# Three of seven FP4 threshold compares made as Sign activations on ScalarE

## The chip, the cores and the metric

The kernel runs on the eight cores of one Trainium2 chip, one batch row of 2048 tokens on each core; nothing passes between cores. The metric is the device time of the slowest core, in microseconds.

## The reference

Two layers, each `x = x + s * silu(ffn(xn))` with `xn = layernorm(x)` and `s` an attention of `xn`. The change lies in the first layer's feed-forward, in which inputs, weights and hidden values are rounded to FP4 in blocks of 16:

```python
_GRID = jnp.array([0.0, 0.5, 1.0, 1.5, 2.0, 3.0, 4.0, 6.0])
_MID = jnp.array([0.25, 0.75, 1.25, 1.75, 2.5, 3.5, 5.0])
def fp4_quant_dequant(x):
    xb = x.reshape(shape[:-1] + (shape[-1] // 16, 16))
    scale = jnp.max(jnp.abs(xb), axis=-1, keepdims=True) / 6.0
    scale = jnp.maximum(scale, 1e-12)
    xn = xb / scale
    idx = jnp.searchsorted(_MID, jnp.abs(xn))
    q = _GRID[idx] * jnp.sign(xn) * scale
    return q.reshape(shape)
def fp4_linear(x, w):
    return jnp.einsum('bsk,nk->bsn', fp4_quant_dequant(x), fp4_quant_dequant(w))
h = silu(fp4_linear(xn, w_gate)) * fp4_linear(xn, w_up)
ffn = fp4_linear(h, w_down)
```

Widths are 1024 (model) and 2816 (hidden). Second layer: a linear and a sliding-window attention, and a feed-forward with int8 weights; neither uses FP4.

## The kernel before, in words

The program runs four phases, one after the other, with a barrier between: `phase_l0f` (first layer's feed-forward), `phase_l0a`, `phase_l1f`, `phase_l1a`. The helper class `Em` collects each engine's instructions in the order in which they are written and puts a semaphore wait ahead of an instruction for whatever it must wait for (a tile that another instruction writes, or that one still reads). There is no scheduler: each engine keeps the order of the source.

`phase_l0f` has three stages.

- Weights: 22 tiles of the gate weight and 22 of the up weight (128 x 1024), then 24 tiles of the down weight (16 of 128 x 1024 and 8 of 128 x 768). Each tile is loaded by SP, quantized, transposed on TensorE (`emit_tp8`, L300) and copied out of PSUM by ScalarE (L307).
- Rows of x: 16 tiles of 128 x 1024 are loaded, normalized (`emit_ln`), quantized, transposed and copied.
- The loop over 16 row tiles and six groups of hidden columns (five of 512, one of 256): gate and up matmuls (L316 into `l0f_psab`), Silu on ScalarE (L412), the product on VectorE (L415), quantization, transposes (L300), a copy (L307), and the down matmuls (L316 into `l0f_psdn`). The next group's gate matmuls stand behind the down matmuls in TensorE's queue.

`emit_quant` (L222) cuts what it gets into slices of 512 columns (the last of 768 gives 256) and calls `_quant_slice` (L232) for each. There are 44 + 44 + 48 slices of weights, 32 of x, and 96 in the loop: 264, of which 24 are 256 wide. A slice takes the block maxima (L244) and their scales (L247 to L254), scales the input into z (L255), has ScalarE make y = |z| (L259) and its sign b4 (L261), and then finds the grid value on VectorE as a sum of seven compares:

```python
MID = [0.25, 0.75, 1.25, 1.75, 2.5, 3.5, 5.0]
WJ = [0.5, 0.5, 0.5, 0.5, 1.0, 1.0, 2.0]
    def cmp(dstb, j, eng="dve"):
        em.op(eng, lambda e: e.tensor_scalar(out=dstb, in0=y, scalar1=MID[j],
                                             scalar2=WJ[j], op0=ALU.is_gt,
                                             op1=ALU.mult),
              ins=[y], outs=[dstb])
```

`cmp` is L265 (f32 in, bf16 out), `add` is L271 (bf16), and the buffers b0 to b3 are used again and again. L287 multiplies by the block scale, L292 by the sign. The sums of slices, their buffers and their order are what the diff edits.

Of the kernel before, what the change touches and what calls it, by code (L numbers as in the profile page):

```python
# [231 lines left out]
def _quant_slice(em, src, dst, W, q, par):  # L232
    nb = W // 16
    o = par * 512
    ob = par * 32
    amax = q["amax"][:, ob:ob + nb]
    scaleb = q["scaleb"][:, ob:ob + nb]
    r = q["r"][:, ob:ob + nb]
    z = q["z"][:, o:o + W]
    y = q["y"][:, o:o + W]  # L240
    b0, b1, b2, b3, b4 = (q[k][:, o:o + W] for k in ("b0", "b1", "b2", "b3", "b4"))
    src3 = src.rearrange("p (f b) -> p f b", b=16)
    z3 = z.rearrange("p (f b) -> p f b", b=16)
# [26 lines left out]
    def add(dstb, a, bb, eng="dve"):  # L270
        em.op(eng, lambda e: e.tensor_tensor(out=dstb, in0=a, in1=bb, op=ALU.add),  # L271
              ins=[a, bb], outs=[dstb])

    cmp(b0, 0)
    cmp(b1, 1)
    add(b2, b0, b1)
    cmp(b0, 2)
    cmp(b1, 3)
    add(b3, b0, b1)
    cmp(b0, 4)  # L280
    cmp(b1, 5)
    add(b2, b2, b3)
    add(b3, b0, b1)
    cmp(b0, 6)
    add(b1, b3, b0)
    add(b0, b2, b1)
    em.op("dve", lambda e: e.tensor_tensor(  # L287
        out=b1.rearrange("p (f b) -> p f b", b=16),
        in0=b0.rearrange("p (f b) -> p f b", b=16),
        in1=scaleb.broadcast_to([P, nb, 16]), op=ALU.mult),  # L290
        ins=[b0, scaleb], outs=[b1])
    em.op("dve", lambda e: e.tensor_tensor(out=dst, in0=b1, in1=b4, op=ALU.mult),  # L292
          ins=[b1, b4], outs=[dst])
# [30 lines left out]
def phase_l0f(nc, em, es, dd, C):  # L324
# [9 lines left out]
    scrb = sb("scrb", [P, 2048], BF16)  # L334
    qs = {"z": sb("qz", [P, 1024]), "y": sb("qy", [P, 1024]),
          "amax": sb("qam", [P, 64]), "scaleb": sb("qsc", [P, 64]),
          "r": sb("qr", [P, 64])}
    for k in ("b0", "b1", "b2", "b3", "b4"):
        qs[k] = sb("q" + k, [P, 1024], BF16)
    stats = sb("stats", [P, 36])  # L340
# [887 lines left out]
def _consts():  # L1228
    iu, ju = np.triu_indices(16)
    a_map = np.array([16] + list(range(16)) + list(iu))  # L1230
    b_map = np.array([16] + [16] * 16 + list(ju))
    scale = np.array([1.0] + [1.0] * 16 +
                     [0.5 if i == j else 1.0 / math.sqrt(2.0)
                      for i, j in zip(iu, ju)])
    SL = np.zeros((17, 153), np.float32)
    SR = np.zeros((17, 153), np.float32)
    for f in range(153):
        SL[a_map[f], f] = 1.0
        SR[b_map[f], f] = 1.0
# [12 lines left out]
    jj = np.arange(256)[None, :]
    mwin = np.where((jj - ii >= 64) & (jj - ii <= 128), 0.0,
                    -1e30).astype(np.float32)
    mdiag = np.where(np.arange(128)[None, :] <= np.arange(128)[:, None],
                     0.0, -1e30).astype(np.float32)
    sq = (scale * scale).astype(np.float32)
    sq1 = np.zeros((128, 1), np.float32)
    sq1[0:128, 0] = sq[0:128]
    sq2 = np.zeros((128, 1), np.float32)  # L1260
    sq2[0:25, 0] = sq[128:153]
    return {"c17": c17.astype(BF), "cbf": cbf.astype(BF), "mwin": mwin,
            "mdiag": mdiag, "sq1": sq1, "sq2": sq2}


def _build(phase):
# [9 lines left out]
    if phase == "l0f":  # L1276
        din("x", [T, D]); din("wg", [I0, D]); din("wu", [I0, D])
        din("wd", [D, I0]); dout("g0", [T, D])
        din("cst_bf", [128, 384], BF16)
    elif phase == "l0a":  # L1280
        din("x", [T, D])
        for n in ("wqT", "wkT", "wvT", "woT"):
            din(n, [D, D])
        din("bqkv", [128, 24]); din("bvrep", [128, D]); din("borep", [128, D])
        din("g0", [T, D]); dout("x1", [T, D])
        din("cst_bf", [128, 384], BF16); din("cst_f32", [128, 256])
    elif phase == "l1f":
        din("x1", [T, D])
        din("wg1T", [D, I1], BF16); din("wu1T", [D, I1], BF16)
        din("wd1T", [I1, D], BF16)  # L1290
        dout("g1", [T, D]); din("cst_bf", [128, 384], BF16)
    elif phase == "l1a":
        din("x1", [T, D])
        for n in ("wq1", "wk1", "wv1"):
            din(n, [D, D])
        din("wout", [2 * D, D]); din("wqf", [128, 16]); din("wkf", [128, 16])
        din("normw_rep", [128, D]); din("g1", [T, D]); dout("y", [T, D])
        din("cst_bf", [128, 384], BF16); din("cst17", [32, 640], BF16)
        din("cst_f32", [128, 258])

    with ExitStack() as es:
        em = Em(nc)
        sems = {d: es.enter_context(nc.semaphore(d)) for d in em.domains}
        cb = es.enter_context(nc.sbuf_tensor("cstb_sb", [128, 384], BF16))
        em.dma("sp", cb[:], dm["cst_bf"])
        C = {"ident": cb[:, 0:128], "mtri": cb[:, 128:256],
             "ones_col": cb[:, 256:257]}
        if "cst_f32" in dm:
            w_cf = int(dm["cst_f32"].shape[1])
            cf = es.enter_context(nc.sbuf_tensor("cstf_sb", [128, w_cf], F32))  # L1310
            em.dma("sp", cf[:], dm["cst_f32"])
            C["mdiag"] = cf[:, 0:128]
            C["mwin"] = cf[:, 0:256]
            if w_cf >= 258:
                C["sq1"] = cf[:, 256:257]
                C["sq2"] = cf[0:32, 257:258]
        if "cst17" in dm:
            c17sb = es.enter_context(nc.sbuf_tensor("c17_sb", [32, 640], BF16))
            em.dma("sp", c17sb[:], dm["cst17"])
            C["c17"] = c17sb[:]  # L1320
        {"l0f": phase_l0f, "l0a": phase_l0a,
         "l1f": phase_l1f, "l1a": phase_l1a}[phase](nc, em, es, dm, C)
        em.barrier()
        block = es.enter_context(nc.Block())
        em.finalize(block, sems)
# [3 lines left out]
def _build_fused():  # L1329
# [18 lines left out]
    din("wout", [2 * D, D]); din("wqf", [128, 16]); din("wkf", [128, 16])  # L1348
    din("normw_rep", [128, D])
    din("cst_bf", [128, 384], BF16); din("cst17", [32, 640], BF16)  # L1350
    din("cst_f32", [128, 386])
    dint("g0", [T, D]); dint("x1", [T, D]); dint("g1", [T, D])
    dm["y"] = nc.dram_tensor("y", [T, D], F32, kind="ExternalOutput").ap()

    with ExitStack() as es:
        em = Em(nc)
        sems = {d: es.enter_context(nc.semaphore(d)) for d in em.domains}
        cb = es.enter_context(nc.sbuf_tensor("cstb_sb", [128, 384], BF16))
        cf = es.enter_context(nc.sbuf_tensor("cstf_sb", [128, 386], F32))
        c17sb = es.enter_context(nc.sbuf_tensor("c17_sb", [32, 640], BF16))  # L1360
        em.dma("sp", cb[:], dm["cst_bf"])
        em.dma("sp", cf[:], dm["cst_f32"])
# [1 line left out]
        C = {"ident": cb[:, 0:128], "mtri": cb[:, 128:256],  # L1364
             "ones_col": cb[:, 256:257], "mdiag": cf[:, 0:128],
             "mwin": cf[:, 128:384], "sq1": cf[:, 384:385],
             "sq2": cf[0:32, 385:386], "c17": c17sb[:]}
        d_l1 = dm
        with ExitStack() as es1:
            phase_l0f(nc, em, es1, dm, C)  # L1370
# [70 lines left out]
```

How the kernel before makes its waits and increments, by code:

```python
            def body(e):  # L142
                for it in self.items[stream]:
                    if it[0] == "w":
                        e.wait_ge(sems[it[1]], it[2])
                    else:
                        _, fn, dom, inc, tag = it
                        instr = fn(e)
                        instr.then_inc(sems[dom], inc)
```

## Time and profile before

| what | us |
|---|---|
| two runs, median | 11138.51 (11104.71 and 11172.32) |
| profiled execution | 11164.26 |
| its span (first to last instruction of its slowest core, core 1) | 11162.7 |
| of it the feed-forward of the first layer | up to 3862 |

The profile follows one execution on its slowest core; a time in it is counted from the first instruction of the span. Of each engine's instructions it gives start and duration, and of an idle engine what released it. A step is priced by the duration of its instruction and by the time from one start to the next.

### The profile page before, as it was taken

The numbers are of one execution on the slowest core, as the hardware profiler recorded it, in microseconds if no ns is written. First come the engines' busy times: TensorE is split into PE (matmuls) and PEld (weight loads), VectorE is DVE, ScalarE is ACT, GpSimd is POOL, SyncE is SP. The second block draws the span as 40 slices with busy tenths as digits, with TensorE's granted clock in tenths as the row PEclk, the third lists the DMA queues.
The fourth block names the chain that finished last, engine by engine and source line by source line (L and its number), as shares of the span: only waits on it lengthen the run. The fifth ranks groups of instructions, "written<-read, shape, count | busy, mean of one in ns | idle before, by whom it ended". The sixth has DMA issues, their size and how long they took to land.

```text
span 11162.7 us, 81751 instructions; the slowest of 8 cores (11087.1 to 11162.7 us)
## 1 busy us (share of the span) xinstructions
PE 3976.4 (36%) x19680; PEld 1937.7 (17%) x19680; DVE 4602.6 (41%) x10944; ACT 1893.8 (17%) x4162; POOL 201.6 (2%) x272
## 2 busy tenths in 40 slices
PE   0000000333333332434223333339734454444444
PEld 0000000111111111111111122227511111211111
DVE  7777766444444323333333333321123333233333
ACT  1111111111111111111111111211222122122121
POOL 0000000000000000000000000000000000000000
PEclk9999999666666655556555655569855555655655
DMA  0000000000000110000000000030110000000000
GB/s 26 25 25 24 22 21 15 4 4 6 4 4 6 36 44 29 2 0 31 0 0 8 23 0 1 0 117 18 56 47 1 28 3 1 31 1 1 31 1 19
DMA packets 54632, 199.08 MB, mean 18 GB/s; under 512 B 5888, under 2 KB 6176, under 8 KB 54176
## 3 DMA queue, kind: packets, MB, share of 16 engines
q1 hardware_dynamic: 54176, 193.85, 5.4%
q8 instruction: 182, 2.98, 0.1%
q14 instruction: 274, 2.24, 0.1%
HBM read 160.27 MB, written 33.55 MB: 17 GB/s over the span
## 4 chain that ended last, share of the span: by engine, by line
DVE 38%; PE 31%; issue 13%; ACT 11%; DMA 3%; DVEq 2%; POOL 1%; ACTq 0%; SPq 0%; POOLq 0%
DVE l0f_qb L265 6%; DVE l0f_qb L271 6%; PE l0a_pspr L316 5%; PE l0f_psab L316 3%; PE l1a_psm L316 3%; PE l0f_psdn L316 3%; PE l0a_pss L316 2%; PE l0a_pstp L300 2%; PE l1a_pso L316 2%; DVEq L145 2%; DVE l0a_pt L306 2%; DVE l0f_qb L287 2%; PE l1f_psg L316 2%; PE l1f_psu L316 2%; PE l1f_psdn L316 2%
## 5 line engine op out<-in xcount | busy, mean ns | idle before, releaser
L300 PE MATMUL l0f_pstp<-cstb_sb,l0f_scrb 128*128 128x128 bf16 x1008 | 136.1, 304 | 2955.7 <-DVE l0f_scrb L292 2955.7
L265 DVE TENSOR_SCALAR l0f_qb<-l0f_qy 128x512 bf16<-128x512 f32 (+1 forms) x1848 | 694.7, 412 | 300.8 <-ACT l0f_qy L259 215.2
L300 PE MATMUL l0a_pstp<-cstb_sb,l0a_p 128*128 128x128 bf16 x2176 | 272.7, 307 | 1485.9 <-DVE l0a_p L659 1042.3
L271 DVE TENSOR_TENSOR l0f_qb<-l0f_qb 128x512 bf16<-128x512 bf16 (+1 forms) x1584 | 652.7, 412 | 140.0 <-DVE l0f_qb L265 3.0
L300 PEld LDWEIGHTS l0f_pstp<-cstb_sb,l0f_scrb 128*128 128x128 bf16 x1008 | 93.4, 134 | 3016.6 <-issue 3016.6
L300 PEld LDWEIGHTS l0a_pstp<-cstb_sb,l0a_p 128*128 128x128 bf16 x2176 | 213.0, 139 | 1532.7 <-issue 1532.7
L316 PE MATMUL l0a_pss<-l0a_kfm,l0a_qcol 64*128 64x512 bf16 (+3 forms) x832 | 339.0, 439 | 207.6 <-ACT l0a_qcol L682 129.0
L415 DVE TENSOR_TENSOR l0f_scrf<-l0f_scrf,l0f_psab 128x512 f32<-128x512 f32 x96 | 61.7, 643 | 840.9 <-PE l0f_psab L316 840.9
L259 ACT ACTIVATE l0f_qy<-l0f_qz 128x512 f32<-128x512 f32 (+1 forms) x264 | 161.4, 611 | 1344.2 <-DVE l0f_qz L255 1344.2
L316 PE MATMUL l0a_pspr<-l0a_pt,l0a_vtm 128*64 128x128 bf16 x2176 | 277.8, 310 | 233.5 <-DVE l0a_pt L306 231.9
L316 PE MATMUL l0f_psdn<-l0f_wdq,l0f_scrb 128*128 128x512 bf16 x704 | 314.8, 624 | 87.6 <-ACT l0f_scrb L307 87.6
L306 DVE COPY l0a_pt<-l0a_pstp 128x1024 bf16<-128x1024 bf16 (+7 forms) x384 | 205.7, 536 | 300.9 <-PE l0a_pstp L300 280.9
L682 ACT ACTIVATE l0a_qcol<-l0a_pspr 64x128 bf16<-64x128 f32 x256 | 69.1, 270 | 1249.5 <-PE l0a_pspr L316 1249.5
L1149 PE MATMUL l1a_pstp<-cstb_sb,l1a_pw 128*128 128x128 bf16 x512 | 74.8, 300 | 577.4 <-POOL l1a_pw L1141 577.4
L316 PEld LDWEIGHTS l0a_pspr<-l0a_pt,l0a_vtm 128*64 128x64 bf16 x2176 | 224.6, 168 | 293.1 <-issue 293.1
L576 DVE TENSOR_REDUCE l0a_mrow<-l0a_pss 128x1 f32<-128x512 f32 x128 | 88.5, 691 | 449.5 <-PE l0a_pss L316 448.0
L769 DVE TENSOR_TENSOR l1f_h3fm<-l1f_sg,l1f_psu 128x256 bf16<-128x256 f32 x192 | 80.9, 421 | 437.4 <-PE l1f_psu L316 431.0
L316 PE MATMUL l0f_psab<-l0f_wgq,l0f_xqfm 128*128 128x512 bf16 (+1 forms) x768 | 224.2, 446 | 1.3 <-ACT l0f_xqfm L307 1.3
L316 PE MATMUL l1f_psg<-l1f_xnfm,l1f_wg 128*128 128x256 bf16 x1536 | 209.6, 282 | 1.4 <-ACT l1f_xnfm L307 1.4
L316 PE MATMUL l1f_psu<-l1f_xnfm,l1f_wu 128*128 128x256 bf16 x1536 | 209.3, 282 | 0.0
L612 DVE TENSOR_REDUCE l0a_mrow<-l0a_pss 128x1 f32<-128x128 f32 (+7 forms) x128 | 97.0, 758 | 224.2 <-ACT l0a_p L595 224.2
L287 DVE TENSOR_TENSOR l0f_qb<-l0f_qb,l0f_qsc 128x512 bf16<-128x512 bf16 (+1 forms) x264 | 176.3, 668 | 28.2 <-DVE l0f_qb L271 0.9
(255 smaller groups left out, 8208.2 us busy)
## 6 DMA issues: line engine op xcount, KB each, us to landing
l0a_xw<-x SPq DMA_DIRECT2D x32, 512.0 KB, 5.0
l1a_xw<-x SPq DMA_DIRECT2D x32, 512.0 KB, 4.8
l0f_scrf<-wg SPq DMA_DIRECT2D x22, 512.0 KB, 3.7
l0f_scrf<-wu SPq DMA_DIRECT2D x22, 512.0 KB, 3.7
l0f_scrf<-wd SPq DMA_DIRECT2D x16, 512.0 KB, 4.0
l0f_scrf<-x SPq DMA_DIRECT2D x16, 512.0 KB, 4.3
g<-l0f_scrf SPq DMA_DIRECT2D x16, 512.0 KB, 2.6
l0a_gw<-g SPq DMA_DIRECT2D x16, 512.0 KB, 4.7
```

The costliest lines, as they stand in the source:

```text
L145: e.wait_ge(sems[it[1]], it[2])
L259: em.op("act", lambda e: e.activation(out=y, in_=z, func=AF.Abs), ins=[z], outs=[y])
L265: em.op(eng, lambda e: e.tensor_scalar(out=dstb, in0=y, scalar1=MID[j], scalar2=WJ[j], op0=ALU.is_gt, op1=ALU.mult), ins=[y], outs=[dstb])
L271: em.op(eng, lambda e: e.tensor_tensor(out=dstb, in0=a, in1=bb, op=ALU.add), ins=[a, bb], outs=[dstb])
L287: em.op("dve", lambda e: e.tensor_tensor(out=b1.rearrange("p (f b) -> p f b", b=16), in0=b0.rearrange("p (f b) -> p f b", b=16), in1=scale ...
L300: last = e.transpose(ps_tp[:, j * 128:(j + 1) * 128], in_=src_bf[:, j * 128:(j + 1) * 128], identity=ident)
L306: em.op(evac, lambda e: e.tensor_copy(out=dst3, in_=src3) if evac != "act" else e.activation(out=dst3, in_=src3, func=AF.Copy), ins=[ps_tp ...
L316: last = e.matmul(ps_ap, lhsT=l, rhs=r, start=(start and i == 0), stop=(stop and i == n - 1))
L576: em.op("dve", lambda e: e.tensor_reduce(out=m_A, in_=sA[:, 0:512], axis=AX.X, op=ALU.max), ins=[sA[:]], outs=[m_A])
L612: em.op("dve", lambda e: e.tensor_reduce(out=m_f, in_=sB[:, 0:b_len + 128], axis=AX.X, op=ALU.max), ins=[sB[:]], outs=[m_f])
L769: em.op("dve", lambda e, pu=pu, hc=hc: e.tensor_tensor(out=h3fm[:, hc * 256:(hc + 1) * 256], in0=sg[:], in1=pu[:, 0:256], op=ALU.mult), in ...
L1149: last = e.transpose(ps_tp[0][:, 256 + b2 * 128:256 + (b2 + 1) * 128], in_=Pwp[:, b2 * 128:(b2 + 1) * 128], identity=ident)
```

## The change

The compares against 2.5, 3.5 and 5.0 become ScalarE activations Sign(y - 2.5), Sign(y - 3.5) and Sign(y - 5.0), whose biases are three columns of a constant that is loaded at the start. VectorE turns the signs into the same weights: `0.5 * s25 + 2` (new L290, one tensor_scalar) and `0.5 * s35 + s50` (new L294, one scalar_tensor_tensor), and adds both. The addition of the two lower pairs into b2 now stands ahead of this.

```diff
@@ _quant_slice
     cmp(b0, 2)
     cmp(b1, 3)
     add(b3, b0, b1)
-    cmp(b0, 4)
-    cmp(b1, 5)
     add(b2, b2, b3)
-    add(b3, b0, b1)
-    cmp(b0, 6)
-    add(b1, b3, b0)
-    add(b0, b2, b1)
+    em.op("act", lambda e: e.activation(out=b0, in_=y, func=AF.Sign,
+                                        bias=q["s25"]),
+          ins=[y, q["s25"]], outs=[b0])
+    em.op("act", lambda e: e.activation(out=b1, in_=y, func=AF.Sign,
+                                        bias=q["s35"]),
+          ins=[y, q["s35"]], outs=[b1])
+    em.op("act", lambda e: e.activation(out=b3, in_=y, func=AF.Sign,
+                                        bias=q["s50"]),
+          ins=[y, q["s50"]], outs=[b3])
+    em.op("dve", lambda e: e.tensor_scalar(out=b0, in0=b0, scalar1=0.5,
+                                           scalar2=2.0, op0=ALU.mult,
+                                           op1=ALU.add),
+          ins=[b0], outs=[b0])
+    em.op("dve", lambda e: e.scalar_tensor_tensor(out=b1, in0=b1, scalar=0.5,
+                                                  in1=b3, op0=ALU.mult,
+                                                  op1=ALU.add),
+          ins=[b1, b3], outs=[b1])
+    add(b0, b0, b1)
+    add(b0, b2, b0)
@@ phase_l0f
-          "r": sb("qr", [P, 64])}
+          "r": sb("qr", [P, 64]),
+          "s25": C["qb"][:, 0:1], "s35": C["qb"][:, 1:2],
+          "s50": C["qb"][:, 2:3]}
@@ _consts, _build_fused, kernel
+    qb = np.tile(np.array([[-2.5, -3.5, -5.0]], np.float32), (128, 1))
-    din("cst_f32", [128, 386])
+    din("cst_f32", [128, 389])
+             "sq2": cf[0:32, 385:386], "qb": cf[:, 386:389], "c17": c17sb[:]}
```

The order on VectorE in one 512-wide slice of the weight stage, before, from the first compare of the second pair (`l0f_qy` is y, `l0f_qb` are b0 to b4, `l0f_qsc` is the block scale; a bracket names whose semaphore the instruction waits for):

```order
L265 TENSOR_SCALAR l0f_qb<-l0f_qy 128x512 [waits dve]
L265 TENSOR_SCALAR l0f_qb<-l0f_qy 128x512
L271 TENSOR_TENSOR l0f_qb<-l0f_qb 128x512 [waits dve]
L265 TENSOR_SCALAR l0f_qb<-l0f_qy 128x512 [waits dve]
L265 TENSOR_SCALAR l0f_qb<-l0f_qy 128x512
L271 TENSOR_TENSOR l0f_qb<-l0f_qb 128x512
L271 TENSOR_TENSOR l0f_qb<-l0f_qb 128x512 [waits dve]
L265 TENSOR_SCALAR l0f_qb<-l0f_qy 128x512 [waits dve]
L271 TENSOR_TENSOR l0f_qb<-l0f_qb 128x512 [waits dve] x2
L287 TENSOR_TENSOR l0f_qb<-l0f_qb,l0f_qsc 128x512 [waits dve]
```

And the same stretch in the changed kernel, where the lines of L287 and L292 are L300 and L305:

```order
L265 TENSOR_SCALAR l0f_qb<-l0f_qy 128x512 [waits dve]
L265 TENSOR_SCALAR l0f_qb<-l0f_qy 128x512
L271 TENSOR_TENSOR l0f_qb<-l0f_qb 128x512 [waits dve] x2
L290 TENSOR_SCALAR l0f_qb<-l0f_qb 128x512 [waits act]
L294 SCALAR_TENSOR_TENSOR l0f_qb<-l0f_qb 128x512 [waits act]
L271 TENSOR_TENSOR l0f_qb<-l0f_qb 128x512 [waits dve] x2
L300 TENSOR_TENSOR l0f_qb<-l0f_qb,l0f_qsc 128x512 [waits dve]
```

Three compares and an addition have left VectorE, two instructions that wait for ScalarE have come, and the sum into b2 stands directly behind the second pair's.

On ScalarE in one pass of the loop, before (L412 is the Silu of the gate, L307 the copy of the transposes):

```order
L412 ACTIVATE l0f_scrf<-l0f_psab 128x512 [waits act,pe,spq1]
L259 ACTIVATE l0f_qy<-l0f_qz 128x512 [waits dve]
L261 ACTIVATE l0f_qb<-l0f_qz 128x512
L307 ACTIVATE l0f_scrb<-l0f_pstp 128x512 [waits dve,pe]
L412 ACTIVATE l0f_scrf<-l0f_psab 128x512 [waits act,pe]
```

And in the changed kernel, where L412 is L427 and L307 is L320 (`cstf_sb` holds the biases):

```order
L427 ACTIVATE l0f_scrf<-l0f_psab 128x512 [waits act,pe,spq3]
L259 ACTIVATE l0f_qy<-l0f_qz 128x512 [waits dve]
L261 ACTIVATE l0f_qb<-l0f_qz 128x512
L281 ACTIVATE l0f_qb<-l0f_qy,cstf_sb 128x512 [waits act,dve]
L284 ACTIVATE l0f_qb<-l0f_qy,cstf_sb 128x512
L287 ACTIVATE l0f_qb<-l0f_qy,cstf_sb 128x512 [waits dve]
L320 ACTIVATE l0f_scrb<-l0f_pstp 128x512 [waits dve,pe]
L427 ACTIVATE l0f_scrf<-l0f_psab 128x512 [waits pe]
```

Three activations stand between the sign of z and the copy; the first and the third wait for VectorE, the first for ScalarE's own y too.

## Rows read from the trace of the kernel before

**Rows 1.** The page's head: the span.

```profile
span 11162.7 us, 81751 instructions; the slowest of 8 cores (11087.1 to 11162.7 us)
```

**Rows 2.** The chain that ended last, shares of the span by engine.

```profile
DVE 38%; PE 31%; issue 13%; ACT 11%; DMA 3%; DVEq 2%; POOL 1%; ACTq 0%; SPq 0%; POOLq 0%
```

**Rows 3.** Windows by stage: length, each engine's busy us (count), PEclk, DMA share, GB/s.

```profile
core 1: us, PE busy (x) PEld busy (x) DVE busy (x) ACT busy (x) POOL busy (x), PEclk, DMA share, GB/s
0.00:1470.00 1470.00, 67.11 (x528) 50.99 (x528) 1135.68 (x2862) 223.56 (x344) 0.20 (x4) 1.00 0.08 24
1470.00:1937.00 467.00, 15.18 (x120) 11.63 (x120) 318.02 (x789) 70.79 (x124) 0.00 (x0) 1.00 0.06 17
1937.00:3862.00 1925.00, 729.19 (x2600) 290.19 (x2600) 843.34 (x2118) 232.96 (x418) 0.00 (x0) 0.67 0.01 5
```

**Rows 4.** Order of time, one weight slice: start, us, engine, line, tiles, [idle before].

```profile
1001.25 0.63 DVE L255 TENSOR_TENSOR l0f_qz<-l0f_scrf,l0f_qr 128x512 f32<-128x512 f32 x1
1001.97 0.63 ACT L259 ACTIVATE l0f_qy<-l0f_qz 128x512 f32<-128x512 f32 x1 [9.72 <-DVE l0f_qz L255]
...
1002.51 0.61 ACT L261 ACTIVATE l0f_qb<-l0f_qz 128x512 bf16<-128x512 f32 x1
1002.71 0.76 DVE L265 TENSOR_SCALAR l0f_qb<-l0f_qy 128x512 bf16<-128x512 f32 x2 [0.83 <-ACT l0f_qy L259]
...
1004.97 0.42 DVE L271 TENSOR_TENSOR l0f_qb<-l0f_qb 128x512 bf16<-128x512 bf16 x1
1005.50 0.77 DVE L265 TENSOR_SCALAR l0f_qb<-l0f_qy 128x512 bf16<-128x512 f32 x2
1006.18 0.95 DVE L271 TENSOR_TENSOR l0f_qb<-l0f_qb 128x512 bf16<-128x512 bf16 x2
1007.24 0.43 DVE L265 TENSOR_SCALAR l0f_qb<-l0f_qy 128x512 bf16<-128x512 f32 x1
1007.77 0.95 DVE L271 TENSOR_TENSOR l0f_qb<-l0f_qb 128x512 bf16<-128x512 bf16 x2
1008.83 0.69 DVE L287 TENSOR_TENSOR l0f_qb<-l0f_qb,l0f_qsc 128x512 bf16<-128x512 bf16 x1
```

**Rows 5.** Groups of instructions by form: count, busy us, mean ns, idle before.

```profile
L261 ACT ACTIVATE l0f_qb<-l0f_qz 128x512 bf16<-128x512 f32 x240 | 147.4, 614 | 0.0
...
L590 ACT ACTIVATE l0a_p<-l0a_pss,l0a_mrow 128x512 bf16<-128x512 f32 x128 | 88.1, 689 | 478.3 <-DVE l0a_mrow L586 470.1 <-DVE l0a_pss L607 8.1
...
L430 ACT ACTIVATE l0f_scrf<-l0f_psdn 128x512 f32<-128x512 f32 x32 | 19.1, 598 | 26.1 <-PE l0f_psdn L316 26.1
...
L261 ACT ACTIVATE l0f_qb<-l0f_qz 128x256 bf16<-128x256 f32 x24 | 9.6, 401 | 0.0
...
L901 DVE SCALAR_TENSOR_TENSOR l1a_xbf<-l1a_xnw,l1a_small,l1a_nwrep 128x1024 bf16<-128x1024 f32 x16 | 20.5, 1284 | 2.7 <-DVE l1a_small L899 2.4
...
L659 DVE TENSOR_SCALAR l0a_p<-l0a_p,l0a_mrow 128x512 bf16<-128x512 bf16 x16 | 5.7, 353 | 1.7
```

**Rows 6.** Order of time in the loop: end of one pass, a 256-wide slice.

```profile
2504.27 3.57 PE L316 MATMUL l0f_psdn<-l0f_wdq,l0f_scrb 128*128 128x512 bf16 x8 [0.95 <-ACT l0f_scrb L307]
...
2511.52 0.69 DVE L415 TENSOR_TENSOR l0f_scrf<-l0f_scrf,l0f_psab 128x512 f32<-128x512 f32 x1 [8.92 <-PE l0f_psab L316]
...
2535.23 0.29 DVE L271 TENSOR_TENSOR l0f_qb<-l0f_qb 128x256 bf16<-128x256 bf16 x1
...
2538.02 0.42 DVE L287 TENSOR_TENSOR l0f_qb<-l0f_qb,l0f_qsc 128x256 bf16<-128x256 bf16 x1
...
2540.09 1.86 PE L316 MATMUL l0f_psdn<-l0f_wdq,l0f_scrb 128*128 128x512 bf16 x4 [0.74 <-ACT l0f_scrb L307]
```

**Rows 7.** Windows in the loop, around the down and gate matmuls.

```profile
2502.70:2507.90 5.20, 4.21 (x13) 1.66 (x14) 0.00 (x0) 0.60 (x1) 0.00 (x0) 0.50 0.00 0
2508.10:2511.40 3.30, 3.30 (x16) 1.27 (x14) 0.00 (x0) 0.60 (x1) 0.00 (x0) 1.00 0.00 0
...
2540.10:2545.30 5.20, 5.20 (x13) 1.85 (x14) 0.00 (x0) 1.20 (x2) 0.00 (x0) 0.50 0.26 104
```

More of the change, by code:

```diff
@@ L1261, in _consts @@
     sq2[0:25, 0] = sq[128:153]
+    qb = np.tile(np.array([[-2.5, -3.5, -5.0]], np.float32), (128, 1))
     return {"c17": c17.astype(BF), "cbf": cbf.astype(BF), "mwin": mwin,
-            "mdiag": mdiag, "sq1": sq1, "sq2": sq2}
+            "mdiag": mdiag, "sq1": sq1, "sq2": sq2, "qbias": qb}
 def _build(phase):
@@ L1278, in _build @@
         din("wd", [D, I0]); dout("g0", [T, D])
-        din("cst_bf", [128, 384], BF16)
+        din("cst_bf", [128, 384], BF16); din("cst_f32", [128, 3])
     elif phase == "l0a":
@@ L1311, in _build @@
             em.dma("sp", cf[:], dm["cst_f32"])
-            C["mdiag"] = cf[:, 0:128]
-            C["mwin"] = cf[:, 0:256]
+            if w_cf >= 128:
+                C["mdiag"] = cf[:, 0:128]
+                C["mwin"] = cf[:, 0:256]
             if w_cf >= 258:
@@ L1316, in _build @@
                 C["sq2"] = cf[0:32, 257:258]
+            if w_cf == 3:
+                C["qb"] = cf
         if "cst17" in dm:
@@ L1358, in _build_fused @@
         cb = es.enter_context(nc.sbuf_tensor("cstb_sb", [128, 384], BF16))
-        cf = es.enter_context(nc.sbuf_tensor("cstf_sb", [128, 386], F32))
+        cf = es.enter_context(nc.sbuf_tensor("cstf_sb", [128, 389], F32))
         c17sb = es.enter_context(nc.sbuf_tensor("c17_sb", [32, 640], BF16))
@@ L1366, in _build_fused @@
              "mwin": cf[:, 128:384], "sq1": cf[:, 384:385],
-             "sq2": cf[0:32, 385:386], "c17": c17sb[:]}
+             "sq2": cf[0:32, 385:386], "qb": cf[:, 386:389], "c17": c17sb[:]}
         d_l1 = dm
@@ L1431 @@
     nc = _get_nc("fused")
-    cstf_fused = np.concatenate([cs["mdiag"], cs["mwin"], cs["sq1"], cs["sq2"]], 1)
+    cstf_fused = np.concatenate([cs["mdiag"], cs["mwin"], cs["sq1"], cs["sq2"],
+                                 cs["qbias"]], 1)
     com = {}
```

## The prediction

> **What bounds the kernel now.** I read the chain that ended last first, then the windows of the stages, then the order of time inside one quantized slice. Of the span of 11162.7 us [rows 1] VectorE holds 38% on that chain and ScalarE only 11% [rows 2]. The windows place the edited helper: it runs in the first layer's feed-forward, which has three stages (weights, rows of x, the gate/up/down loop), and after 3862 us no line of the diff runs. In all three VectorE is the busiest engine: 1135.68 of 1470 us, 318.02 of 467, 843.34 of 1925 [rows 3].
>
> That VectorE is busy for 77% of the first stage does not mean that it has 23% to spare. In the order of time of one slice [rows 4] each VectorE instruction that needs the one before starts about 0.105 us behind its end (1004.97 + 0.42 to 1005.50), and the only longer stop is 0.83 us, until ScalarE has made y (L259). So a slice is one serial chain on VectorE, and next slices queue behind it. The loop is serial too: TensorE's down and gate matmuls follow the slice, and the next slice follows them [rows 6]. Hence whatever the middle of a slice gains or loses counts in full, 264 times: 44 + 44 + 48 + 32 + 96 slices, of which 8 + 16 = 24 are 256 wide and 240 are 512 wide (the two L261 rows [rows 5] have these counts).
>
> **The change part by part.** Call E the end of the second-pair addition into b3 (L271 at 1004.97, so E = 1005.39). Up to E nothing changes. From E to the start of L287, the old path takes 1008.83 - 1005.39 = 3.44 us [rows 4]: three compares and four additions, of which five start behind a wait for the one before.
>
> What goes from VectorE: three compares (L265 for 2.5, 3.5 and 5.0) and one addition. What comes: one tensor_scalar on bf16 (new L290) and one scalar_tensor_tensor (new L294). VectorE alone would gain. But b0, b1 and b3 are written by ScalarE now, and these buffers are still read until E (b0, b1) and until the end of the next addition (b3). The order shows the wait on VectorE before the first and the third Sign; and both new VectorE instructions wait for ScalarE. So the Signs can't run ahead: they start after E, while VectorE has one addition left (0.42 us) and then stands. Behind it stand the rest of the slice, the next slice, and, through the transposes, TensorE.
>
> The new path, 512 wide, from E:
> - VectorE to ScalarE: 1001.25 + 0.63 to 1001.97, so 0.09 us [rows 4].
> - Three Signs with a bias read from SBUF. A Sign without one takes 0.614 us (L261) [rows 5]. What the bias costs is bounded by two rows of the same shape out of PSUM: 0.689 with (L590), 0.598 without (L430), so 0.091 more [rows 5]; I take 0.705 us for one. The first of two adjacent activations is followed 0.54 us later by the second, though it takes 0.63 (1001.97 to 1002.51) [rows 4], an overlap of 0.09, so the pitch is 0.61. Together 0.61 + 0.61 + 0.705 = 1.925.
> - ScalarE to VectorE: 1001.97 + 0.63 to 1002.71, so 0.11 us.
> - L294. No row shows this operation on 512 bf16 elements. Above: L901, the same operation on 1024, takes 1.284 us [rows 5]; L287, two operands at the slower rate, takes 0.69 for 512 [rows 4], and half of L901's elements at that rate (1.04 ns each) and a scalar from memory would be 0.75. Below: 0.42, the rate of the bf16 additions L271. I take 0.69, since L901 is the only row of the operation and fits that rate.
> - Two additions, 0.425 each, and three gaps of 0.105: 1.165.
>
> Sum: 0.09 + 1.925 + 0.11 + 0.69 + 1.165 = 3.98, that is 0.54 us more than 3.44. The new L290 (0.35 by L659, the same operation on bf16 [rows 5]) costs nothing: it starts at E + 0.90, when the first Sign has landed, and is over at E + 1.25, while VectorE waits for the third until E + 2.1. With that cover gone it would cost 0.35 plus a gap.
>
> 256 wide: the old path is 2538.02 - (2535.23 + 0.29) = 2.50 us [rows 6]. The new one has Signs of 0.401 + 0.091 = 0.49 at a pitch of 0.40, L294 at 0.425 and additions of 0.29: 0.09 + 1.29 + 0.11 + 0.425 + 0.895 = 2.81, so 0.31 more.
>
> All slices: 240 x 0.54 + 24 x 0.31 = 129.6 + 7.4 = 137 us. ScalarE's own work grows by 792 instructions, but the copies out of PSUM that stand behind the Signs (new L320) wait for transposes that come later anyway. SP's and POOL's queues keep their work; the constant load is three columns wider.
>
> Of the pitch, the page "ScalarE: Activation LUTs" of the Trainium skill (What ACT_TABLE_LOAD costs) says that back-to-back activations overlap by about 93 ns; the trace agrees with 0.09 for activations without a bias in memory, and shows none with one. By the page the sum stays at 137.
>
> Of L294, the page "Vector Engine (DVE) Microarchitecture Reference" of the Trainium skill (5.1 Performance modes) lists copy, cast, tensor_scalar and tensor_tensor as the operations with modes above one element per cycle; scalar_tensor_tensor is not in its list. By that rule 0.69 us holds and the sum is 137; at tensor_tensor's rate it would be 70. No row here shows which.
>
> The profiled execution took 11164.3 us, so it would become 11301. The two runs have a median of 11138.5, which is 25.8 lower; carried over to it: 11138.5 + 137 = 11276 us, 1.2% slower. A change under about 2% is one that a measurement of this kernel hardly tells from none.
>
> **The rivals.**
> - No overlap between Signs that read a bias. Nothing in the trace shows two such in a row. Pitch 0.705 in place of 0.61 adds 0.19 (0.18 at 256): 240 x 0.73 + 24 x 0.49 = 187 us, so 11326.
> - L294 runs at the rate of L271 (0.42; 0.29 at 256). For it: both its tensors are bf16, as L271's are. Then 0.27 x 240 + 0.175 x 24 = 70 us, so 11209.
> - Not slower: the new forms cost what their plain neighbours cost, Signs 0.614 at a pitch of 0.54 (0.40 and 0.33 at 256) and L294 0.42. The new path is then 3.48 us, so 0.04 x 240 = 10 us, 11148, no change. It is decided at L590 against L430: only if the 0.091 us between them is not the bias. I see no step that would make the path shorter than before, since the three Signs can't start before E.
> - Slower by over 2%: TensorE's clock. In the loop the granted clock is 0.50 when the down matmuls start and 1.00 later, the lower level (1.2 GHz), then the upper (2.4 GHz). It was still 0.50 until 2507.9, 3.6 us after they started at 2504.27, and 1.00 from 2508.1; in the last pass of a row tile it was 0.50 until 2545.3, 5.2 us after 2540.09 [rows 6, 7]. The 0.54 us of longer idling comes just ahead of this. If the rise comes later in each pass by the 1.6 us between these two, half of that is lost, 0.8 us x 96 = 77, in all 214 us (1.9%, 11353); it takes 1.8 us a pass to be beyond 2% (223 us). If instead the rise keeps its moment while the matmuls start later, half of the 0.54 comes back in each of 96 passes, 26 us in all.
>
> **How the numbers follow.** Forecast 0.62 (11276). Signs without overlap 0.13 (11326), fast L294 0.13 (11209), plain rates 0.04 (11148), clock 0.08 (11353 and above). The range, 11200 to 11350, takes in the second and third, with the spread of the two runs before (11104.7 to 11172.3, 34 us to each side) beside the middle. Faster by over 2% has no mechanism that I can name: 0.03. Slower by over 2% is most of the clock's case and the top of the first rival: 0.09. The rest, 0.88, is within 2%.
>
> **What would show it.** In the profile after: VectorE with fewer busy us but a longer span in each of the three stages; a wait of VectorE at L290 of about 0.4 us and at L294 of about 0.9 us, ended by ScalarE, 264 times each; Signs of 0.70 us at a pitch of 0.61; L294 at 0.69 us; L287's successor (L300) starting about 3.98 us after E. The weight stage alone should grow by 128 x 0.54 + 8 x 0.31 = 72 us and the x stage by 17. The forecast is wrong if L294 reads 0.42, if the Signs start ahead of E, if a table load stands among them, or if the loop grows by much more or less than 48 us.

## The result and the profile after

The changed kernel takes 11287.5 us (median of 11 runs, 11252.1 to 11360.9), the kernel before 11155.4 (median of 10). The ratio is 1.014, with a 95% interval from 1.011 to 1.017: the change makes the kernel slower, by 1.1 to 1.7%. The forecast was 11276 us and 1.2%.

The chain that ended last in the kernel after, as shares of its span of 11286.5 us (the profiled execution took 11288.07 us). ScalarE stands at 15% in place of 11% [rows 2], VectorE at 35% in place of 38%:

```profile
DVE 35%; PE 30%; ACT 15%; issue 13%; DMA 3%; DVEq 2%; POOL 1%; SPq 1%; ACTq 0%; POOLq 0%
```

Windows of the three stages in the kernel after, core 1 (columns as in [rows 3]):

```profile
0.00:1545.00 1545.00, 67.05 (x528) 50.86 (x528) 1064.13 (x2590) 482.84 (x752) 0.20 (x4) 1.00 0.08 23
1545.00:2030.00 485.00, 15.16 (x120) 11.60 (x120) 301.14 (x726) 132.71 (x220) 0.00 (x0) 1.00 0.06 16
2030.00:4017.00 1987.00, 739.02 (x2600) 293.50 (x2600) 794.83 (x1925) 409.53 (x707) 0.00 (x0) 0.66 0.01 5
```

VectorE's work in the weight stage fell from 1135.68 us [rows 3] to 1064.13, and the stage grew by 75 all the same. Where it went is read from one slice. Order of time in the weight stage after, VectorE and ScalarE, from the second pair of compares (L300 is what L287 was in [rows 4]):

```profile
1009.53 0.76 DVE L265 TENSOR_SCALAR l0f_qb<-l0f_qy 128x512 bf16<-128x512 f32 x2
1010.40 0.96 DVE L271 TENSOR_TENSOR l0f_qb<-l0f_qb 128x512 bf16<-128x512 bf16 x2
1010.92 0.72 ACT L281 ACTIVATE l0f_qb<-l0f_qy,cstf_sb 128x512 bf16<-128x512 f32 x1 [2.37 <-DVE l0f_qb L271]
1011.54 0.71 ACT L284 ACTIVATE l0f_qb<-l0f_qy,cstf_sb 128x512 bf16<-128x512 f32 x1
1011.74 0.29 DVE L290 TENSOR_SCALAR l0f_qb<-l0f_qb 128x512 bf16<-128x512 bf16 x1 [0.39 <-ACT l0f_qb L281]
1012.16 0.71 ACT L287 ACTIVATE l0f_qb<-l0f_qy,cstf_sb 128x512 bf16<-128x512 f32 x1
1012.97 0.69 DVE L294 SCALAR_TENSOR_TENSOR l0f_qb<-l0f_qb 128x512 bf16<-128x512 bf16 x1 [0.93 <-ACT l0f_qb L287]
1013.76 0.95 DVE L271 TENSOR_TENSOR l0f_qb<-l0f_qb 128x512 bf16<-128x512 bf16 x2
1014.82 0.69 DVE L300 TENSOR_TENSOR l0f_qb<-l0f_qb,l0f_qsc 128x512 bf16<-128x512 bf16 x1
```

ScalarE stands idle for 2.37 us ahead of the first Sign, until the addition ends, though y has been there all that time. Then VectorE stands for 0.39 us at L290 and for 0.93 us at L294, and the bracket names ScalarE both times. The addition into b3 ends at about 1010.40 + 0.43 = 1010.83, and L300 starts at 1014.82: 3.99 us, where the old path had 3.44.

Groups by form in the kernel after (512 wide; mean ns and idle time behind the bars):

```profile
L281 ACT ACTIVATE l0f_qb<-l0f_qy,cstf_sb 128x512 bf16<-128x512 f32 x240 | 173.2, 722 | 573.0 <-DVE l0f_qb L271 573.0
L284 ACT ACTIVATE l0f_qb<-l0f_qy,cstf_sb 128x512 bf16<-128x512 f32 x240 | 169.6, 707 | 0.0
L287 ACT ACTIVATE l0f_qb<-l0f_qy,cstf_sb 128x512 bf16<-128x512 f32 x240 | 169.5, 706 | 0.0
...
L294 DVE SCALAR_TENSOR_TENSOR l0f_qb<-l0f_qb 128x512 bf16<-128x512 bf16 x240 | 166.1, 692 | 222.9 <-ACT l0f_qb L287 222.9
```

How the stages grew is read from two lines on one core, core 4, in each kernel: the first L192 opens the x stage, and the first and last product of the loop (L415 before) frame the loop. The instructions of these lines before (duration min/median/max in ns, then first and last start in us):

```profile
L192 DVE TENSOR_REDUCE l0f_stats<-l0f_scrf x16: 1219/1221/1221, 1467.0 to 1914.2; 128x1 f32<-128x1024 f32 x16
...
L415 DVE TENSOR_TENSOR l0f_scrf<-l0f_scrf,l0f_psab x96: 420/687/690, 1949.5 to 3845.1; 128x512 f32<-128x512 f32 x80, 128x256 f32<-128x256 f32 x16
```

And after, where the product is L430:

```profile
L192 DVE TENSOR_REDUCE l0f_stats<-l0f_scrf x16: 1219/1220/1221, 1542.3 to 2006.5; 128x1 f32<-128x1024 f32 x16
...
L430 DVE TENSOR_TENSOR l0f_scrf<-l0f_scrf,l0f_psab x96: 420/687/690, 2042.8 to 3989.3; 128x512 f32<-128x512 f32 x80, 128x256 f32<-128x256 f32 x16
```

Weights 1467.0 to 1542.3 (+75.3), x 482.5 to 500.5 (+18.0), the loop from its first to its last product 1895.6 to 1946.5 (+50.9): 144 us in all. The spans of the slowest core, core 1 in both profiles, differ by 123.8 only. On it the three stages grew by 154, since its loop went from 1895.4 to 1956.6 (for 100 us of the latter its clock was at 0.81, of which more below), but the later phases, which the diff doesn't touch, took 7298 us before (from 3864.5 on) and 7267 after (from 4019.2 on).

### The profile page after: what moved, and what is told of

It reads as the page before. It is cut to its first block, busy times and chain, and to the rows that moved or that the text cites. A ratio compares the mean times of both kernels' runs of the same rounds, so it can differ in the third digit from the quotient of the medians.

```text
span 11286.5 us, 82120 instructions; the slowest of 8 cores (11246.2 to 11286.5 us)
## 1 busy us (share of the span) xinstructions
PE 3958.0 (35%) x19680; PEld 1935.1 (17%) x19680; DVE 4465.3 (40%) x10416; ACT 2389.4 (21%) x4954; POOL 201.6 (2%) x272
## 4 chain that ended last, share of the span: by engine, by line
DVE 35%; PE 30%; ACT 15%; issue 13%; DMA 3%; DVEq 2%; POOL 1%; SPq 1%; ACTq 0%; POOLq 0%
PE l0a_pspr L329 4%; DVE l0f_qb L271 4%; DVE l0f_qb L265 4%; PE l0f_psab L329 3%; PE l1a_psm L329 3%; PE l0f_psdn L329 3%; PE l0a_pss L329 2%; PE l0a_pstp L313 2%; PE l1a_pso L329 2%; DVE l0a_pt L319 2%; DVEq L145 2%; ACT l0f_qb L284 2%; DVE l0f_qb L300 2%; DVE l0f_qb L294 2%; PE l1f_psg L329 2%
## 5 line engine op out<-in xcount | busy, mean ns | idle before, releaser
L271 DVE TENSOR_TENSOR l0f_qb<-l0f_qb 128x512 bf16<-128x512 bf16 (+1 forms) x1320 | 545.4, 413 | 140.5 <-DVE l0f_qb L265 2.3
L265 DVE TENSOR_SCALAR l0f_qb<-l0f_qy 128x512 bf16<-128x512 f32 (+1 forms) x1056 | 390.2, 411 | 243.6 <-ACT l0f_qy L259 215.0
L430 DVE TENSOR_TENSOR l0f_scrf<-l0f_scrf,l0f_psab 128x512 f32<-128x512 f32 x96 | 61.8, 643 | 850.7 <-PE l0f_psab L329 850.7
L281 ACT ACTIVATE l0f_qb<-l0f_qy,cstf_sb 128x512 bf16<-128x512 f32 (+1 forms) x264 | 185.4, 702 | 616.2 <-DVE l0f_qb L271 616.2
L294 DVE SCALAR_TENSOR_TENSOR l0f_qb<-l0f_qb 128x512 bf16<-128x512 bf16 (+1 forms) x264 | 176.3, 668 | 236.6 <-ACT l0f_qb L287 236.6
```

The lines of the kernel that those rows point to most:

```text
L281: em.op("act", lambda e: e.activation(out=b0, in_=y, func=AF.Sign, bias=q["s25"]), ins=[y, q["s25"]], outs=[b0])
L294: em.op("dve", lambda e: e.scalar_tensor_tensor(out=b1, in0=b1, scalar=0.5, in1=b3, op0=ALU.mult, op1=ALU.add), ins=[b1, b3], outs=[b1])
```

## The experiments

All stage times are of core 4, read as above, unless another core is named. "In full" means that each pass of the loop gives what its slice gains or loses; "in steps", that the period of a row tile moves by whole steps of about 3.4 us (about 119.5 us before the change, 122.9 after). The diffs are abridged, and some lines of them are told in short.

**Buffers of their own for the Signs.**

```diff
+    for k in ("c0", "c1", "c2"):
+        qs[k] = sb("q" + k, [P, 512], BF16)
...
-    Sign(y - 2.5) -> b0;  Sign(y - 3.5) -> b1;  Sign(y - 5.0) -> b3
+    Sign(y - 2.5) -> c0;  Sign(y - 3.5) -> c1;  Sign(y - 5.0) -> c2
```

> The three Signs write buffers of their own, so they need not wait for the end of the second-pair addition (E); all operations stay. Theory (the loss is ScalarE's chain behind E): VectorE no longer waits at the tensor_scalar and the scalar_tensor_tensor, a 512-wide slice is 0.92 us shorter than in the kernel before (0.60 at 256), so the weight stage goes from 1467 to about 1344 us and the x stage from 482 to about 453. Rival (ScalarE's added work or a contention of the two engines is what costs, not the order): both stages stay above those of the kernel before, near 1542 and 500. Of the loop: if each pass gives its slice in full, 1895 goes to 1812 and the total is about 10920; if the period of a row tile moves in steps with the clock's rise, 1844 and about 10955.

Order of time, weight stage, slowest core (core 7):

```profile
1001.35 0.76 DVE L265 TENSOR_SCALAR l0f_qb<-l0f_qy 128x512 bf16<-128x512 f32 x2 [0.83 <-ACT l0f_qy L259]
1001.67 0.71 ACT L282 ACTIVATE l0f_qc<-l0f_qy,cstf_sb 128x512 bf16<-128x512 f32 x1
...
1004.48 0.29 DVE L291 TENSOR_SCALAR l0f_qc<-l0f_qc 128x512 bf16<-128x512 bf16 x1
1004.68 0.68 DVE L295 SCALAR_TENSOR_TENSOR l0f_qc<-l0f_qc 128x512 bf16<-128x512 bf16 x1
```

and its two stage lines:

```profile
L192 DVE TENSOR_REDUCE l0f_stats<-l0f_scrf x16: 1219/1220/1221, 1342.2 to 1761.0; 128x1 f32<-128x1024 f32 x16
...
L433 DVE TENSOR_TENSOR l0f_scrf<-l0f_scrf,l0f_psab x96: 420/687/690, 1794.2 to 3634.3; 128x512 f32<-128x512 f32 x80, 128x256 f32<-128x256 f32 x16
```

The Signs now run beside the first compares, both waits of VectorE are gone, and the same operations give a kernel that is faster than both: 10959.1 us, ratio to the kernel before 0.983 (0.978 to 0.987). The weight stage is 1342.2 us where 1344 was expected, x 452.0 for 453. So the reused buffers, which make the Signs wait, and not ScalarE's added work, are what made the change slow. The loop went from 1895.6 to 1840.1: -55, near the 51 of the steps and not the 83 of "in full".

**A plain addition for the scalar_tensor_tensor.**

```diff
-    scalar_tensor_tensor(out=b1, in0=b1, scalar=0.5, in1=b3, mult, add)
+    add(b1, b1, b3)
```

> The scalar_tensor_tensor is replaced by a plain addition, s35 + s50, which leaves out the factor 0.5. Theory (all of a slice behind ScalarE's third Sign is on the path): 0.27 us less a slice than the changed kernel, so weights 1542 to 1507 and x 500 to 491. Rival (VectorE's part is covered by something else): no change. Of the loop: in full, 1948 to 1924; in steps, back to 1895 with 119.5 us a row tile.

The product's line on core 4, then on core 6:

```profile
L427 DVE TENSOR_TENSOR l0f_scrf<-l0f_scrf,l0f_psab x96: 420/687/690, 1998.4 to 3927.9; 128x512 f32<-128x512 f32 x80, 128x256 f32<-128x256 f32 x16
...
L427 DVE TENSOR_TENSOR l0f_scrf<-l0f_scrf,l0f_psab x96: 420/687/690, 1998.0 to 3892.0; 128x512 f32<-128x512 f32 x80, 128x256 f32<-128x256 f32 x16
```

The weight stage is 1507.1 us, as expected (1507). The loop is 1894.0 us on core 6, as in the kernel before, but 1929.5 on core 4. The granted clock of TensorE tells these cores apart. A window over gate and up matmuls in one pass on core 4 (columns as in [rows 3]):

```profile
2059.00:2063.00 4.00, 4.00 (x17) 1.59 (x15) 0.00 (x0) 0.60 (x1) 0.00 (x0) 0.81 0.00 0
```

Here the clock is at 0.81, between its two levels. By the clock's records in the trace, cores 2 to 5 had it at 0.81 for 194 to 275 us of the loop, and their loops took 1918 to 1930 us. The other four had none of it, and theirs took 1894 to 1896, as the reading in steps expects. The total (11247) is no measure of the edit: from its first L192 to that of the next phase, the second layer's feed-forward took 832 to 850 us on four cores and 758 to 766 on the other four.

**No bias for the Signs.**

```diff
-    activation(out=b0, in_=y, func=AF.Sign, bias=q["s25"])
+    activation(out=b0, in_=y, func=AF.Sign)
...
```

> The three Signs read no bias from memory (they compare with zero, which leaves out the thresholds). Theory (the operand costs 0.09 us in each Sign and counts three times on the path): pitch 0.54 and duration 0.61, 0.25 us less a slice, weights 1542 to about 1509, x 500 to 492. Rival (the operand's cost overlaps with the Sign ahead of it): only the first counts, 0.09 a slice, weights 1530. Of the loop: in full about 1925, in steps 1895.

```profile
L192 DVE TENSOR_REDUCE l0f_stats<-l0f_scrf x16: 1219/1220/1220, 1505.7 to 1961.1; 128x1 f32<-128x1024 f32 x16
...
L427 DVE TENSOR_TENSOR l0f_scrf<-l0f_scrf,l0f_psab x96: 420/687/690, 1996.3 to 3891.5; 128x512 f32<-128x512 f32 x80, 128x256 f32<-128x256 f32 x16
```

Weights 1505.7 us (1509 expected, 1530 by the rival): the bias costs in all three Signs. A slice is still (1505.7 - 1467.0) / 136 = 0.28 us longer than before the change, and the loop is 1895.2, what it was before: in the loop's length 0.28 us in each of 96 passes doesn't show.

**The Signs in the loop alone.**

```diff
+    if q.get("signs"):   # set ahead of the loop
+        ... the three Signs and what follows
+    else:
+        ... the seven compares
```

> The Signs in the loop's 96 slices alone; the weights and x keep the seven compares. Theory: weights 1467 and x 482 as before, the loop 1946 to 1957 as in the changed kernel, in all about 11206. Rival (the loop's growth comes from where the earlier stages leave it): the loop stays near 1895.

```profile
L192 DVE TENSOR_REDUCE l0f_stats<-l0f_scrf x16: 1219/1220/1221, 1467.2 to 1914.2; 128x1 f32<-128x1024 f32 x16
...
L440 DVE TENSOR_TENSOR l0f_scrf<-l0f_scrf,l0f_psab x96: 420/687/689, 1949.1 to 3898.3; 128x512 f32<-128x512 f32 x80, 128x256 f32<-128x256 f32 x16
```

The two earlier stages are as before and the loop takes 1949.2 us: its growth is its own. The one execution took 11170.4 us beside 11160.7 for the kernel before in the same job, less than the 51 us that the loop grew; a total of one execution doesn't show so little.

**No Signs, but the compares ahead of the additions.** This keeps the operations of the kernel before, changes their order, and gives the compares the buffers that this order needs.

```diff
-    cmp(b0, 0); cmp(b1, 1); add(b2, b0, b1); cmp(b0, 2); cmp(b1, 3); ...
+    for j, dstb in enumerate((b0, b1, b3, d0, c0, c1, c2)):
+        cmp(dstb, j)
+    add(b2, b0, b1); add(b3, b3, d0); add(c0, c0, c1)
+    add(b2, b2, b3); add(c0, c0, c2); add(b0, b2, c0)
```

> No Signs: the seven compares stay on VectorE, but all write buffers of their own and stand ahead of the six additions, so that only the last addition starts behind a wait for the one right before it. Theory (what a slice loses before the change is the gap behind each dependent instruction, 0.105 us and the lost overlap of 0.08): a 512-wide slice is 1.27 us shorter than in the kernel before, weights 1467 to about 1298 us, x 482 to 442. Rival (the gaps come after every instruction, dependent or not): no change. Of the loop: if each pass gives its slice in full, 1895 goes to 1780; if a row tile's period moves in steps, it stays at the 116.0 us of the kernel with own buffers, so 1840. Total about 10830 or 10890.

Order of time in its weight stage, VectorE on core 0:

```profile
903.40 0.42 DVE L271 TENSOR_TENSOR l0f_qb<-l0f_qb 128x512 bf16<-128x512 bf16 x1
903.74 0.42 DVE L271 TENSOR_TENSOR l0f_qb<-l0f_qb,l0f_qd 128x512 bf16<-128x512 bf16 x1
...
904.75 0.42 DVE L271 TENSOR_TENSOR l0f_qc<-l0f_qc 128x512 bf16<-128x512 bf16 x1
905.27 0.43 DVE L271 TENSOR_TENSOR l0f_qb<-l0f_qb,l0f_qc 128x512 bf16<-128x512 bf16 x1
```

```profile
L192 DVE TENSOR_REDUCE l0f_stats<-l0f_scrf x16: 1219/1220/1220, 1277.6 to 1683.1; 128x1 f32<-128x1024 f32 x16
...
L413 DVE TENSOR_TENSOR l0f_scrf<-l0f_scrf,l0f_psab x96: 420/687/690, 1715.7 to 3503.6; 128x512 f32<-128x512 f32 x80, 128x256 f32<-128x256 f32 x16
```

The first of these two lines is of core 4, the second of core 1. Additions that need nothing from the one right ahead follow at 0.34 us (903.40 to 903.74), the one that does at 0.52 (904.75 to 905.27), with the same 0.42 us for each. Weights 1277.6 us, less than the 1298 expected: a slice gained 189.4 / 136 = 1.39 us. With every operation still on VectorE the kernel takes 10825.2 us, 0.971 (0.965 to 0.977). The loop was missed: it took 1787.9 us on core 1, where 1780 or 1840 was expected. (On cores 2 to 5 it took 1791 to 1801, and these four had the clock at 0.81 for 105 to 129 us of it.)

**Both.** Own buffers, and the order with the waits taken out.

```diff
+    Sign(y - 2.5) -> c0;  Sign(y - 3.5) -> c1;  Sign(y - 5.0) -> c2
+    cmp(b0, 0); cmp(b1, 1); cmp(b3, 2); cmp(d0, 3)
+    add(b2, b0, b1); 0.5 * c0 + 2 -> c0; add(b3, b3, d0); 0.5 * c1 + c2 -> c1
+    add(b2, b2, b3); add(c0, c0, c1); add(b0, b2, c0)
```

> Signs in buffers of their own and the wait-free order together: four compares, five additions, one tensor_scalar, one scalar_tensor_tensor. Theory: a 512-wide slice is 1.71 us shorter than before (0.44 shorter than with the order alone), weights about 1239 us, x 427, total near 10720. Rival (VectorE then waits for the third Sign): 0.1 to 0.5 us a slice less gain, weights 1255 to 1300. Of the loop: in full 1740; in steps two or three steps of 3.4 us a row tile below 116.0, so 1738 to 1790.

```profile
L192 DVE TENSOR_REDUCE l0f_stats<-l0f_scrf x16: 1219/1220/1221, 1229.3 to 1622.0; 128x1 f32<-128x1024 f32 x16
...
L429 DVE TENSOR_TENSOR l0f_scrf<-l0f_scrf,l0f_psab x96: 420/687/690, 1653.0 to 3388.7; 128x512 f32<-128x512 f32 x80, 128x256 f32<-128x256 f32 x16
```

Weights 1229.3 us, x 423.7, loop 1735.7, in all 10716.7 us: 0.959 (0.953 to 0.965), the best of the measured ratios and close to the 10720 expected. Of it the order alone gives most; the three Signs add (1277.6 - 1229.3) / 136 = 0.36 us a slice, where 0.44 was expected.

**The loop's steps.** The stores of g close each row tile, so two of them in a row give its period (start, us, queue and line, from core 4). Before, 119.56 us:

```profile
3140.36 0.32 SPq L128 DMA_DIRECT2D g<-l0f_scrf  x1
...
3259.92 0.32 SPq L128 DMA_DIRECT2D g<-l0f_scrf  x1
```

After the change, 122.87 us:

```profile
3264.59 0.32 SPq L128 DMA_DIRECT2D g<-l0f_scrf  x1
...
3387.46 0.32 SPq L128 DMA_DIRECT2D g<-l0f_scrf  x1
```

The kernel with own buffers has 116.05, the one without biases 119.46, the one with both edits 109.26, all on core 4, and the one with the order alone a mean of 112.6 on core 1. Slices 0.55 us longer, 0.28 longer and 0.92 shorter give one step of 3.4 us more, none, and one less.

What makes up for the rest is TensorE. Windows from the first to the last product of the loop, in this order: before, after, without biases, own buffers, both edits (all core 4), and the order alone (core 1):

```profile
1949.50:3845.10 1895.60, 719.79 (x2570) 286.92 (x2570) 834.71 (x2091) 227.40 (x410) 0.00 (x0) 0.67 0.01 5
2042.80:3989.30 1946.50, 719.48 (x2570) 288.10 (x2570) 786.58 (x1900) 402.67 (x695) 0.00 (x0) 0.67 0.01 4
1996.30:3891.50 1895.20, 695.84 (x2570) 281.57 (x2570) 786.49 (x1901) 376.40 (x695) 0.00 (x0) 0.67 0.01 5
1794.20:3634.30 1840.10, 748.70 (x2570) 296.48 (x2570) 769.39 (x1901) 392.45 (x695) 0.00 (x0) 0.66 0.01 5
1653.00:3388.70 1735.70, 722.99 (x2570) 288.94 (x2570) 734.38 (x1900) 392.78 (x695) 0.00 (x0) 0.68 0.01 5
1715.70:3503.60 1787.90, 743.39 (x2570) 296.50 (x2570) 774.45 (x2090) 227.47 (x410) 0.00 (x0) 0.67 0.01 5
```

The second number is the length of the loop, the third the busy time of TensorE, for the same 2570 matmuls in each kernel. Without biases they take 24.0 us less than before, with own buffers 28.9 more, with the order alone 23.6 more; in the changed kernel they take what they took before (719.48 and 719.79). With TensorE's part taken out, the loop moved by +51.2 us after the change, +23.6 without biases, -84.4 with own buffers, -163.1 with both edits and -131.3 with the order alone: that is what the slices gain or lose in full (for the first four 48, 30, -83 and -155 by the forecast and the expectations). So the slices do count in full, and what hides or adds to it is the time that TensorE needs for unchanged work.

This time goes with the granted clock. Windows in the loop after, core 1, over the start of the down matmuls in two passes of one row tile (the third number from the end is the clock's share):

```profile
3082.30:3085.10 2.80, 2.80 (x7) 0.95 (x8) 0.00 (x0) 0.00 (x0) 0.00 (x0) 0.50 0.00 0
...
3103.10:3109.00 5.90, 5.90 (x15) 1.99 (x16) 0.00 (x0) 0.00 (x0) 0.00 (x0) 0.50 0.01 3
```

In one pass the clock is at its lower level for the first 2.8 us, in the next for 5.9. Summed over the trace of core 4, from the first down matmul of a pass to the next product, the clock was at its lower level for 25.9 us of a row tile before and after the change, for 22.9 without biases and for 29.5 with own buffers; these stretches took 42.9, 42.9, 41.4 and 44.7 us. A difference of 3 us or more at the lower level goes with half of it in time, as the two levels (1.2 and 2.4 GHz) would have it. Why the sum of slices and TensorE's part comes out at these periods, and not between, stays open.

**TensorE kept at work in the loop.** To see what the clock is worth there, matmuls that nothing reads were put behind the up matmuls.

```diff
+            nfill = 48 if W == 512 else 32
+            emit_mm(em, ps_ab[((hg + 1) % 2) * 2][:],
+                    [(xcol(c % 8), wgq[:, c * 64:c * 64 + 512])
+                     for c in range(nfill)], tag=f"fill{tt}.{hg}")
```

> The kernel before, with 48 matmuls (32 in a 256-wide pass) that nothing reads put into the loop behind the up matmuls, so that TensorE works through most of the slice; they add work that the reference doesn't have. Theory (the fall of the granted clock in each pass's idle time, and its late rise, set the loop's period): the clock stays at 1.00 in the loop, the down and gate matmuls take 0.216 us each from the start, a row tile takes 4 x 18.66 + 16.93 + 14.0 = 105.6 us in place of 119.5, and the loop about 1679 in place of 1895. Rival (the period is not the clock's): the loop stays at 1895 or grows.

> The same filling (44 and 29 matmuls) in the kernel with buffers of their own for the Signs, whose slices are 0.92 us (0.60 at 256) shorter. Theory: with no rise to wait for, each pass gives its slice in full: a row tile is 5 x 0.92 + 0.60 = 5.2 us shorter than in the filled kernel before, about 100.4, the loop 83 shorter, about 1596; the same slices gave 3.4 us a tile and 55 without the filling. Rival (steps have another cause, such as the tile's own order): 3.4 us a tile again, or none.

> The filling (40 and 26 matmuls) in the kernel with own buffers and wait-free order. Theory: slices 1.78 us shorter than before (by the weight stage, 0.9 of it at 256), a row tile about 95.5 us, the loop about 1520 in place of 1735; total near 10717 - 215 = 10500. Rival (the added matmuls cost clock in the later phases, or hold up the transposes): the loop above 1600, or the later phases longer by the same.

The kernel before, filled: on core 0, windows over the down matmuls of one pass, over the up and filling matmuls behind them, and over the loop from its first to its last product; then the loop on core 4.

```profile
2646.80:2650.00 3.20, 3.20 (x9) 1.18 (x8) 0.00 (x0) 0.00 (x0) 0.00 (x0) 0.52 0.02 5
2652.00:2664.00 12.00, 11.95 (x55) 5.29 (x54) 8.00 (x20) 1.74 (x3) 0.00 (x0) 1.00 0.00 0
...
1947.90:3768.10 1820.20, 1554.95 (x6755) 688.67 (x6891) 834.02 (x2090) 227.49 (x410) 0.00 (x0) 0.92 0.01 5
...
1946.70:3751.70 1805.00, 1684.99 (x6891) 721.03 (x6890) 834.19 (x2090) 227.53 (x410) 0.00 (x0) 0.84 0.01 5
```

On core 0 the clock is at 1.00 through the filling, but the down matmuls of this pass, behind the short idle time around the transposes, still go at the lower level, and the expected 1679 us were missed: the loop took 1820.2 us (1895.3 unfilled), with the clock at the lower level for 273 us of it (1249 unfilled). With own buffers core 0 took 1673.7 (1839.7 unfilled; 1596 expected), with both edits 1573.0 (1734.3; 1520 expected). Core 4 took 1805.0, 1682.6 and 1580.3, but in the first of these its clock was at 0.81 for 1454 us of the loop and at the lower level for 38 only: with hardly any fall to that level this loop was shorter than core 0's. VectorE's slices are the same filled and unfilled, so 75 to 166 us of the loop hang on the clock. The cause of the steps can't be read from these kernels: their clock still falls, and on core 0 the first two are 147 us apart where 83 was expected. The last of them took 10582 to 10635 us in four runs, the kernel before 11098 to 11262 in seven beside it, and 10500 was expected; no ratio with an interval was had for it.

## Why the prediction was right

- The wait. Three Signs that write buffers still being read can't start before E, and VectorE stands behind them. Both waits came as forecast (0.39 and 0.93 us for 0.4 and 0.9), and the path from E to the block scale is 3.99 us for 3.98. The kernel with own buffers, in which both waits are gone and the same operations are faster than before, shows that these waits are the whole loss.
- The unknown prices. L294 takes 0.692 us for 0.69, so the rival with 0.42 falls (its own sum comes to 69 us, not 70). The page "Vector Engine (DVE) Microarchitecture Reference" of the Trainium skill (5.1 Performance modes) does not list this operation among those with faster modes; the row agrees with it. The Signs take 0.722, 0.707 and 0.706 us at a pitch of 0.62 (1010.92 to 1011.54) for 0.705 and 0.61, so Signs with a bias overlap as plain ones do, and that rival falls too. The trace of the kernel before already pointed this way: behind L590, 0.69 us long and with its bias in memory, the read of its accumulator starts 0.59 us after it (5996.45 to 5997.04). The page "ScalarE: Activation LUTs" of the Trainium skill (What ACT_TABLE_LOAD costs) has an overlap of 93 ns; the second and third Sign bear it out (0.71 long, 0.62 apart). Without biases the weight stage was 36.6 us shorter, so the rival of plain rates was wrong at the bias, where it was to be decided.
- L290 is hidden: it takes 0.29 us, and VectorE waits for 0.93 us behind it.
- The stages: weights +75.3 us for 72, x +18.0 for 17, the loop +50.9 for 48 on core 4 (+61 on the slowest core). In each of them VectorE has fewer busy us and the stage is longer, as forecast.
- What was luck behind a right sum: "whatever the middle of a slice gains or loses counts in full, 264 times". For VectorE's part it does, in all three stages. But a pass of the loop also holds TensorE's matmuls, and the sum took it as given that their time stays. In this change it did stay (719.79 and 719.48 us), so the 48 us met 50.9. In the other kernels the same matmuls took 24 us less to 29 more: slices 0.28 us longer then cost nothing in the loop, and slices 0.92 us shorter gave 55 of 83. Nothing in the prediction says for which slices TensorE's time stays. The clock, which the prediction had as a rival with 77 us more and, in a second case, with 26 us back, is what moves it; for this change it moved it by 0.3 us.

## What to carry to other kernels

Before an operation goes to an idle engine, look at the buffer that it writes: where the first engine still reads that buffer, the two engines take turns, and the move adds the second engine's latency to the path; a buffer of its own turned the same edit from 1.4% slower to 1.7% faster. On a chain of short instructions of one engine, look at the gaps before looking for another engine: putting independent instructions between dependent ones gave 2.9% with no change in the work, and both together 4.1%. In a loop whose TensorE rests in each pass, price a small change by an experiment, not by its length, and read TensorE's busy time for the same matmuls in both kernels beside the length of the loop.

## What the runs showed of the hardware that was not expected

- On cores whose clock shows its two levels alone in the loop, a row tile has a period of about 109.3, 112.6, 116.1, 119.5 or 122.9 us: steps of about 3.4 us, in kernels whose slices are between 1.75 us shorter and 0.55 us longer than before the change. The slices' own time moves in full, and the time of the unchanged matmuls makes up the difference.
- A granted clock of 0.81, between the two levels, shows on some cores of an execution and not on others: for 194 to 275 us of the loop on four cores of the kernel with the plain addition, whose loops took 1918 to 1930 us beside 1894 to 1896. One core's loop is not a measure before its clock is known.
- The first of three Signs in a row takes 0.015 to 0.016 us more than the next two (722 against 707 and 706 ns).
- The second layer's feed-forward, which no edit touches, took 758 to 766 us on four cores and 832 to 850 on the other four of that execution. The granted clock from 7400 to 8150 us was 0.84 on core 2 and 0.77 and 0.78 on cores 0 and 7. The difference is as much as an edit of 0.3 us a slice is worth, and stage times of one core tell such edits apart where totals of one execution don't.
